# A state-space recurrence inside a vision tower: adding the outflow to the rows in pairs of steps, and the bypass four half steps into a row group

## Chip, cores, metric

One core of one Trainium2 chip runs the whole kernel. The metric is the device time in microseconds of one execution.

## What is computed

64 images of 3 x 96 x 96 are cut into 36 patches each (2,304 tokens), embedded to D = 192, then pass one selective state-space block and one expert block with two-level routing (4 groups of 8 experts, 4 chosen per token). Cut to what matters here, the state-space block is one sequence of steps over the tokens' normed rows x:

```python
bc = x @ W_bc                                  # B_sel, C_sel: 16 values per token
delta = clamp(rms(softplus(x @ W_dt @ W_dtp + b_dt)))
half = 0.5 * delta[..., None] * A
A_bar = (1 + half) / (1 - half)
Bx = sqrt(delta)[..., None] * B_sel / (1 - half) * 0.5 * (x + x_prev)
h = A_bar * h_before + Bx                      # per token: D x 16 states
y = sum_n(C_sel[n] * h[n]) + D_param * x
hidden = hidden + y
```

36 steps of the recurrence, in each of which all 64 images advance by one token.

## The kernel before

The engines have hand-written instruction lists, joined by semaphores. The 36 steps are cut into three row groups q = 0, 1, 2 of STEPS = 12 steps. Each step is two half steps (hh = 0 and 1, each for half of the 16 x 64 states), so a row group has HS = 24 half steps k, and n_ = 24 q + k counts all 72. PAIRS = 6 is the number of pairs of steps in a row group. In each half step n:

- TensorE (loop at L1109) issues `inflow(n+1)` (L1005, the new input times B, 4 matmuls in 8 records), one to four `log_decay` matmuls for the next pair of steps (L989), and `outflow(n-2)` (L1025, the states times C, summed over the states in PSUM bank YB, 4 matmuls in 8 records). Between them stand the matmuls of the row group behind (`back(q-1, k)`: transposes, router) and of the one ahead (`front(q+1, k)`: transposes L902, projections L963).
- ScalarE turns each decay matmul into a decay factor (`decay`, L747, Tanh) and does the activations of `front`, among them its visits to the exponential and logarithm table.
- VectorE (loop at L1429) runs `state(n)`: two additions of the earlier state into PSUM (L1308) and two multiplications by the decay (L1316), on 128x384 each. `inflow(n+1)` waits for `state(n-1)`, `outflow(n-2)` for `state(n-2)`. VectorE also has `emit(step)` (L1326): at the start of every even half step from n = 4 it adds the outflow of step n/2 - 2 out of bank YB to the rows `hb(q)` in SBUF. TensorE's outflow of the next step waits for this addition (semaphore `ye`), since there is room for one step in the bank. `emit` waits for four outflow signals of its step (`y`), the last of which TensorE gives in the half step before.
- `bypass(q)` (L1289 to L1297, operation L1295) adds a term of the current token, ub times a per-row factor cb, to the rows: six operations with both tensor inputs in SBUF, at k = 3 of row group 0 and k = 1 of the others. The first `emit` of a row group waits for it (`fs2`). `columns(q, 1)` (L1176) sets the C matrix of the second half of the group's steps, at k = 2.
- GpSimd builds `b_diag` (L466) for every step and runs the wide operations of `front(q+1, k)`: for q + 1 = 2 `pairs_sum` (L489) at k = 1, `direct_scale` (L501) at k = 2, `direct_add` (L506) at k = 3, `spread_c` (L515) at k = 4, and L546 and L550 at k = 5, which wait for `one_off` (L1199) of VectorE at k = 5.
- `back(q-1, 0)` and `back(q-1, 3)` of VectorE take the statistics of the finished rows; they wait for `ye`.

The states live in a ring of three steps (`s_t[:, step % 3]`), so `state(n)` also waits for `outflow(n-6)`. After the recurrence, `back(2, i)` finishes the last row group. Then a second block matches tokens to blocks of 128 and runs the experts, with gathers and scatters by GpSimd's DMA queue.

Of the kernel before, what the change touches and what calls it, by code (L numbers as in the profile page):

```python
# [11 lines left out]
ALU = mybir.AluOpType  # L12
# [7 lines left out]
D = 192  # L20
# [4 lines left out]
Q = 3  # L25
TP = 128
STEPS = 2 * WP
# [20 lines left out]
def tower(nc, t, out):  # L48
    ctx = ExitStack()
    with ctx:  # L50
# [9 lines left out]
        ps = ctx.enter_context(nc.psum_tensor("ps", [128, 8, 512], F32))  # L60
# [70 lines left out]
        c_diag = sb("c_diag", [128, 2 * WP * 2, 4, 32])  # L131
# [63 lines left out]
        def hb(q):  # L195
            return h2[:, q]
# [640 lines left out]
        def _(pe):  # L837
# [173 lines left out]
            def outflow(k):  # L1011

                step, hh = k // 2, k % 2
                q, tt = step // STEPS, step % STEPS
                th = tt // WP
                pe.wait_ge(s["s"], 2 * (k + 1))
                if hh == 0:
                    if tt % WP == 0:
                        pe.wait_ge(s["cd"], 2 * q + th + 1)
                    if step >= 1:  # L1020
                        pe.wait_ge(s["ye"], step)
                for j2 in range(2):
                    for half in range(2):
                        o = 64 * th + 32 * half
                        last = pe.matmul(ps[o:o + 32, YB, 0:D], c_diag[:, 2 * tt + half, 2 * hh + j2, :],  # L1025
                                         s_t[:, step % 3, hh, half, j2 * D:(j2 + 1) * D],
                                         start=(hh == 0 and j2 == 0), stop=(hh == 1 and j2 == 1), skip_group_check=True)
                        if j2 == 1:
                            last.then_inc(s["y"], 1)
# [79 lines left out]
            for q in range(Q):  # L1109
                for k in range(HS):  # L1110
# [6 lines left out]
                    todo = decays(q, k)  # L1117
                    if todo:
                        log_decay(*todo[0])
                    if n_ >= 2:  # L1120
                        outflow(n_ - 2)
                    if now:
                        embed(*now)
# [17 lines left out]
        def _(dve):  # L1141
# [173 lines left out]
                        dve.wait_ge(s["y"], 2 * (k - 6) + 1 + half)  # L1315
                    dve.tensor_tensor(s_t[:, step % 3, hh, half], parts[half], a_t[:, pair % 2, step % 2, hh, half], ALU.mult).then_inc(s["s"], 1)  # L1316

            def emit(step):

                q, tt = step // STEPS, step % STEPS  # L1320
                th, g = tt // WP, tt % WP
                dve.wait_ge(s["y"], 4 * (step + 1))
                if tt == 0:
                    dve.wait_ge(s["fs2"], q + 1)
                mine = hb(q)[64 * th:64 * th + 64, g, :]
                dve.tensor_tensor(mine, ps[64 * th:64 * th + 64, YB, 0:D], mine, ALU.add).then_inc(s["ye"], 1)  # L1326

            def back(q, i):
                if i in (0, 3):
                    dve.wait_ge(s["ye"], STEPS * (q + 1) - (1 if i == 0 else 0))  # L1330
                    for g in range(i, i + 3):
                        stats(hb(q), 1, g, "st2")
                if i == 3:
# [95 lines left out]
            for q in range(Q):  # L1429
                for k in range(HS):  # L1430
                    n_ = HS * q + k
                    if n_ >= 4 and n_ % 2 == 0:
                        emit(n_ // 2 - 2)
                    done = embeds(q, k - 1)
                    if done:
                        embedded(*done)
                    state(n_)
                    if q == 0 and k < 2:
                        first_rows(k + 1)
                    if k == (3 if q == 0 else 1):  # L1440
                        bypass(q)
                    if k == 2:
                        columns(q, 1)
                    if done:
                        summed(*done)
                    if q > 0:
                        back(q - 1, k)
                    if q + 1 < Q:
                        front(q + 1, k)
            emit(STEPS * Q - 2)  # L1450
            emit(STEPS * Q - 1)
            for i in range(HS):
                back(Q - 1, i)

# [383 lines left out]
```

## Time and profile before

| | us |
|---|---|
| median of 3 runs (lowest, highest) | 994.79 (989.81, 1006.84) |
| the profiled execution | 992.79 |
| its span, first to last instruction | 990.9 |
| TensorE busy | 834.9 (84%) |
| VectorE busy | 339.0 (34%) |
| ScalarE busy | 321.1 (32%) |
| GpSimd busy | 389.4 (39%) |

The span is the profiled execution from its first to its last instruction; 1.9 us of the measured time lie around it. The busy shares are averages over stages of different kinds: until about 384 us the embedding and the recurrence run, until about 465 us the last row group's routing and the matching of tokens, and then the experts, which are mostly TensorE's. The mean granted clock of TensorE is 0.896 of 2.4 GHz.

### The profile page before, as it was taken

How to read it: one execution, taken by the hardware profiler on the slowest of the kernel's cores; microseconds unless marked ns; L12 is line 12 of the kernel's file. 1: busy time of each engine (PE TensorE's matmuls, PEld its weight loads, DVE VectorE, ACT ScalarE, POOL GpSimd, SP SyncE). 2: the span in 40 equal slices, each digit the busy share in tenths (PEclk: the TensorE clock that was granted, in tenths of full speed). 3: DMA queues.
4: the chain of work that ended last, by engine and by line, in shares of the span. 5: the costliest groups of instructions: out<-in, count | busy, mean ns of one | idle time of the engine just before them, and what ended most of it. 6: DMA issues, size and time to landing. Idle time of an engine off the chain costs nothing.

```text
span 990.9 us, 18289 instructions
## 1 busy us (share of the span) xinstructions
PE 834.9 (84%) x5604; PEld 712.5 (72%) x5605; DVE 339.0 (34%) x946; ACT 321.1 (32%) x730; POOL 389.4 (39%) x373
## 2 busy tenths in 40 slices
PE   3877888868798985478899998899999989999993
PEld 3775556645455643356899988899988989989993
DVE  2364654795689694474010100010101100101110
ACT  3646667546533442034122121122211212221220
POOL 5234473254312110023244444455544444535553
PEclk9867989987678998565999998999999999999998
DMA  9602500400122010260242477625265665262224
GB/s 197 144 18 54 130 1 8 96 2 1 23 50 79 1 30 24 52 191 15 73 87 42 91 196 192 144 44 132 42 138 130 140 173 127 49 178 43 43 43 107
DMA packets 63104, 82.42 MB, mean 83 GB/s; under 512 B 8833, under 2 KB 48850, under 8 KB 63026
## 3 DMA queue, kind: packets, MB, share of 16 engines
q1 hardware_dynamic: 45202, 61.76, 23.7%
q0 software_dynamic: 17856, 20.07, 12.5%
q8 instruction: 27, 0.44, 0.2%
q14 instruction: 19, 0.16, 0.1%
HBM read 60.55 MB, written 14.86 MB: 76 GB/s over the span
## 4 chain that ended last, share of the span: by engine, by line
PE 25%; DMA 18%; issue 8%; DVE 3%; ACT 1%; DVEq 1%; POOL 0%; POOLq 0%; ACTq 0%
PE ps L1688 12%; DMA acc_dram<-ys,ixs 11%; DMA xg<-rows_dram,ixg 6%; PE ps L1681 5%; PE ps L1682 5%; DVE same_blk L1551 1%; PE ps L1659 1%; PE ps L1674 1%; DVE is_row L1784 1%; ACT is_blk L1607 1%; PE ps L1675 1%; PE ps L1648 0%; POOL acc_dram L1579 0%; DVE ixs L1810 0%; DVEq L1803 0%
## 5 line engine op out<-in xcount | busy, mean ns | idle before, releaser
L1579 POOL DMA_INDIRECT acc_dram<-ys,ixs x92 | 146.1, 1588 | 247.1 <-DVE ixg L1811 157.1
L1681 PE MATMUL ps<-xa,w1a 128*128 128x128 f32 x1104 | 217.2, 278 | 6.1 <-issue 5.0
L1688 PE MATMUL ps<-w,ht 128*128 128x192 f32 x1104 | 208.3, 341 | 12.6 <-issue 10.5
L1682 PE MATMUL ps<-xb,w1b 65*128 65x128 f32 x1104 | 213.8, 275 | 0.0
L1688 PEld LDWEIGHTS ps<-w,ht 128*128 128x128 f32 x1104 | 186.2, 198 | 21.4 <-issue 21.0
L1637 ACT ACTIVATE ht<-ps 128x768 f32<-128x768 f32 x92 | 74.6, 811 | 389.1 <-PE ps L1682 389.1
L1808 DVE TENSOR_SCALAR ys<-ps,xg 128x192 f32<-128x192 f32 x92 | 38.5, 418 | 463.6 <-PE ps L1688 263.3
L1681 PEld LDWEIGHTS ps<-xa,w1a 128*128 128x128 f32 x1104 | 170.8, 192 | 12.8 <-issue 10.9
L1682 PEld LDWEIGHTS ps<-xb,w1b 65*128 65x128 f32 x1104 | 167.7, 191 | 0.0
L747 ACT ACTIVATE a_t<-ps,cols 128x384 f32<-128x384 f32 x144 | 81.9, 581 | 135.6 <-PE ps L989 133.2
L1558 POOL DMA_INDIRECT xg<-rows_dram,ixg x96 | 95.0, 989 | 34.4 <-issue 28.9
L989 PE MATMUL ps<-l_row,sel 96*128 96x384 f32 x144 | 66.6, 473 | 24.0 <-ACT a_t L747 23.4
L1005 PE MATMUL ps<-u_row,b_diag 64*128 64x192 f32 x576 | 74.9, 384 | 6.6 <-DVE s_t L1316 6.1
L1025 PE MATMUL ps<-s_t,c_diag 128*32 128x192 f32 x576 | 67.3, 360 | 13.1 <-DVE h L1326 13.0
L1308 DVE TENSOR_TENSOR ps<-ps,s_t 128x384 f32<-128x384 f32 x140 | 71.5, 556 | 8.0 <-PE ps L1005 7.5
L1316 DVE TENSOR_TENSOR s_t<-ps,a_t 128x384 f32<-128x384 f32 x144 | 73.0, 547 | 3.7 <-PE ps L1005 3.2
L989 PEld LDWEIGHTS ps<-l_row,sel 96*128 96x128 f32 x144 | 28.8, 203 | 61.9 <-ACT a_t L747 43.1
L466 POOL TENSOR_TENSOR b_diag<-mask,u_row 128x512 f32<-128x512 f32 x36 | 39.2, 1095 | 85.2 <-PE ps L1005 74.5
L1005 PEld LDWEIGHTS ps<-u_row,b_diag 64*128 64x128 f32 x576 | 52.3, 209 | 23.3 <-issue 22.0
L1025 PEld LDWEIGHTS ps<-s_t,c_diag 128*32 128x32 f32 x576 | 30.0, 117 | 36.5 <-issue 23.8
L894 PE MATMUL ps<-w_t,xt 128*128 128x192 f32 x216 | 46.2, 373 | 3.7 <-ACT xt L631 3.7
L894 PEld LDWEIGHTS ps<-w_t,xt 128*128 128x128 f32 x216 | 42.1, 223 | 6.7 <-ACT xt L631 6.4
(232 smaller groups left out, 823.0 us busy)
## 6 DMA issues: line engine op xcount, KB each, us to landing
w<-in_L_ffn_W SPq DMA_DIRECT2D x32, 576.0 KB
w1a<-in_L_ffn_W SPq DMA_DIRECT2D x32, 384.0 KB
x_in<-in_x SPq DMA_DIRECT2D x36, 192.0 KB, 4.6
w1b<-in_L_ffn_W SPq DMA_DIRECT2D x32, 192.0 KB
u_row<-ub SPq DMA_DIRECT2D x14, 156.0 KB, 2.8
rows_dram<-row SPq DMA_DIRECT2D x6, 336.0 KB, 3.8
h<-in_L_tok_pos_emb SPq DMA_DIRECT2D x6, 288.0 KB, 5.6
acc_dram<-h SPq DMA_DIRECT2D x6, 288.0 KB, 3.5
```

The lines of the kernel that those rows point to most:

```text
L747: act.activation(a_t[:, pair % 2, :, hh, half, j2 * D:(j2 + 1) * D], ps[:, decay_bank(pair, c), 0:2 * D].rearrange("p (t d) -> p t d", t=2 ...
L894: last = pe.matmul(ps[:, banks(q, g)[2], 0:D], xt[:, g % 2, j * 128:(j + 1) * 128], w_t[:, j, :], start=(j == 0), stop=(j == NCH - 1), ski ...
L989: pe.matmul(ps[:, decay_bank(pair, c), 0:2 * D], sel[:, 2 * hh + j2, :], l_row[:, half, slot:slot + 2, :].rearrange("p t d -> p (t d)"), s ...
L1005: last = pe.matmul(ps[:, 2 * hh + half, j2 * D:(j2 + 1) * D], b_diag[r, step % BDR, 8 * (2 * hh + j2):8 * (2 * hh + j2) + 8, :].rearrange( ...
L1025: last = pe.matmul(ps[o:o + 32, YB, 0:D], c_diag[:, 2 * tt + half, 2 * hh + j2, :], s_t[:, step % 3, hh, half, j2 * D:(j2 + 1) * D], start ...
L1316: dve.tensor_tensor(s_t[:, step % 3, hh, half], parts[half], a_t[:, pair % 2, step % 2, hh, half], ALU.mult).then_inc(s["s"], 1)
L1558: pool.indirect_dma_start(xg[:, j, :], None, rows_dram, bass.IndirectOffsetOnAxis(ixg[:, j:j + 1], 0))\
L1579: pool.indirect_dma_start(acc_dram, bass.IndirectOffsetOnAxis(ixs[:, j:j + 1], 0), ys[:, j, :], None, compute_op=ALU.add).then_inc(s["adde ...
L1637: act.activation(ht[:, j % 2, :].rearrange("p (b m) -> p b m", b=2), ps[:, b:b + 2, 0:MH], ACT.Gelu)\
L1681: pe.matmul(dst, w1a[:, k, c * 128:(c + 1) * 128], xa[:, x, :], start=True, stop=False)
L1682: last = pe.matmul(dst, w1b[:, k, c * 128:(c + 1) * 128], xb[:, x, :], start=False, stop=True)
L1688: last = pe.matmul(ps[:, b, 0:D], ht[:, x, c * BLK:(c + 1) * BLK], w2[:, k, c, :], start=(c == 0), stop=(c == MC - 1))
```

## The change

Bank YB takes two steps side by side: step s writes the columns (s % 2) * 192 to (s % 2 + 1) * 192. `emit` takes a pair of steps and adds 384 columns to two rows of each token group by one operation; it runs at half steps n with n % 4 = 2, from n = 6, behind `state(n)`. `outflow` waits for `ye` only at the first half of an even step. TensorE issues no outflow at n % 4 = 2 and two at n % 4 = 3; the other half steps are as before. `bypass` moves to k = 5 in every row group and `columns(q, 1)` to k = 4. The statistics' waits count pairs.

```diff
@@ TensorE, outflow(k)
-                    if step >= 1:
-                        pe.wait_ge(s["ye"], step)
+                    if step >= 2 and step % 2 == 0:
+                        pe.wait_ge(s["ye"], step // 2)
...
-                        last = pe.matmul(ps[o:o + 32, YB, 0:D], c_diag[:, 2 * tt + half, 2 * hh + j2, :],
+                        last = pe.matmul(ps[o:o + 32, YB, step % 2 * D:(step % 2 + 1) * D], c_diag[:, 2 * tt + half, 2 * hh + j2, :],
@@ TensorE, loop over half steps
-                    if n_ >= 2:
+                    if n_ >= 3 and n_ % 4 == 3:
+                        outflow(n_ - 3)
+                    if n_ >= 2 and n_ % 4 != 2:
                         outflow(n_ - 2)
@@ VectorE, emit
-            def emit(step):
-                q, tt = step // STEPS, step % STEPS
+            def emit(pair):
+                q, tt = pair // PAIRS, 2 * (pair % PAIRS)
                 th, g = tt // WP, tt % WP
-                dve.wait_ge(s["y"], 4 * (step + 1))
+                dve.wait_ge(s["y"], 8 * (pair + 1))
...
-                mine = hb(q)[64 * th:64 * th + 64, g, :]
-                dve.tensor_tensor(mine, ps[64 * th:64 * th + 64, YB, 0:D], mine, ALU.add).then_inc(s["ye"], 1)
+                mine = hb(q)[64 * th:64 * th + 64, g:g + 2, :]
+                dve.tensor_tensor(mine, ps[64 * th:64 * th + 64, YB, 0:2 * D].rearrange("p (g d) -> p g d", g=2), mine, ALU.add).then_inc(s["ye"], 1)
@@ VectorE, back(q, i)
-                    dve.wait_ge(s["ye"], STEPS * (q + 1) - (1 if i == 0 else 0))
+                    dve.wait_ge(s["ye"], PAIRS * (q + 1) - (1 if i == 0 else 0))
@@ VectorE, loop over half steps
-                    if n_ >= 4 and n_ % 2 == 0:
-                        emit(n_ // 2 - 2)
...
                     state(n_)
                     if q == 0 and k < 2:
                         first_rows(k + 1)
-                    if k == (3 if q == 0 else 1):
+                    if k == 5:
                         bypass(q)
-                    if k == 2:
+                    if n_ >= 6 and n_ % 4 == 2:
+                        emit((n_ - 6) // 4)
+                    if k == 4:
                         columns(q, 1)
...
-            emit(STEPS * Q - 2)
-            emit(STEPS * Q - 1)
+            emit(PAIRS * Q - 1)
```

## Rows read from the trace of the kernel before

**Rows 1.** Windows: start:end, length, busy us of each engine, clock, DMA.
```profile
200.00:300.00 100.00, 78.50 (x456) 50.57 (x456) 72.36 (x148) 46.43 (x103) 36.91 (x33) 0.76 0.09 19
...
465.00:991.00 526.00, 480.02 (x3507) 459.00 (x3505) 49.61 (x277) 106.91 (x279) 241.03 (x188) 0.97 0.47 105
```

**Rows 2.** Waits, 90 to 430 us: who for whom, total us, times, longest.
```profile
DVE h L1326 <- PE ps L1025: 35.2, 20, 3.9
...
PE ps L989 <- ACT a_t L747: 23.2, 18, 6.5
...
PE ps L1025 <- DVE h L1326: 13.0, 5, 7.4
...
PE ps L1005 <- DVE s_t L1316: 6.1, 9, 1.8
```

**Rows 3.** Timeline of VectorE, 196 to 212 us: start, length, instruction.
```profile
198.88 10.77 DVE L1295 SCALAR_TENSOR_TENSOR h<-ub,cb,h 128x192 f32<-128x192 f32 x6
209.69 0.36 DVE L1326 TENSOR_TENSOR h<-ps,h 64x192 f32<-64x192 f32 x1
```

**Rows 4.** Timeline of GpSimd in the same stretch.
```profile
202.58 2.72 POOL L501 TENSOR_TENSOR work<-xn_all,dpar 128x1152 f32<-128x1152 f32 x1
205.38 2.61 POOL L506 TENSOR_TENSOR h<-h,work 128x1152 f32<-128x1152 f32 x1
```

**Rows 5.** The bypass's line in row groups 1 and 2: min/median/max ns.
```profile
L1295 DVE SCALAR_TENSOR_TENSOR h<-ub,cb,h x6: 405/1982/2819, 198.9 to 209.3; 128x192 f32<-128x192 f32 x6
...
L1295 DVE SCALAR_TENSOR_TENSOR h<-ub,cb,h x6: 409/414/1212, 310.4 to 312.0; 128x192 f32<-128x192 f32 x6
```

**Rows 6.** Timeline of TensorE: inflow (L1005), outflow (L1025), idle time before in brackets.
```profile
116.67 0.92 PE L1005 MATMUL ps<-u_row,b_diag 64*128 64x192 f32 x8
...
120.57 0.92 PE L1005 MATMUL ps<-u_row,b_diag 64*128 64x192 f32 x8
...
201.52 0.92 PE L1005 MATMUL ps<-u_row,b_diag 64*128 64x192 f32 x8
...
210.20 1.49 PE L1025 MATMUL ps<-s_t,c_diag 128*32 128x192 f32 x8 [7.38 <-DVE h L1326]
...
214.67 0.92 PE L1005 MATMUL ps<-u_row,b_diag 64*128 64x192 f32 x8
...
218.56 0.92 PE L1005 MATMUL ps<-u_row,b_diag 64*128 64x192 f32 x8
...
219.41 0.84 PE L1025 MATMUL ps<-s_t,c_diag 128*32 128x192 f32 x8
220.18 0.92 PE L1005 MATMUL ps<-u_row,b_diag 64*128 64x192 f32 x8
```

**Rows 7.** Timeline of all engines at 219 to 226 us.
```profile
219.82 1.49 POOL L515 TENSOR_TENSOR x_p<-bc,mask_r 128x768 f32<-128x768 f32 x1 [1.60 <-ACT bc L663]
...
225.59 0.69 PE L989 MATMUL ps<-l_row,sel 96*128 96x384 f32 x1 [3.34 <-ACT a_t L747]
```

**Rows 8.** Windows at the start of row group 2.
```profile
310.00:320.00 10.00, 7.92 (x39) 4.22 (x37) 9.62 (x28) 2.33 (x4) 1.77 (x3) 0.66 0.00 0
320.00:330.00 10.00, 9.26 (x72) 5.32 (x71) 8.00 (x18) 6.93 (x14) 3.70 (x5) 1.00 0.01 2
```

**Rows 9.** Timeline of TensorE, the first outflow of row group 2.
```profile
313.77 1.50 PE L1025 MATMUL ps<-s_t,c_diag 128*32 128x192 f32 x8 [1.87 <-DVE h L1326]
```

**Rows 10.** Timeline, 380 to 385 us, the end of the recurrence.
```profile
380.86 1.01 DVE L1316 TENSOR_TENSOR s_t<-ps,a_t 128x384 f32<-128x384 f32 x2
...
382.41 1.50 PE L1025 MATMUL ps<-s_t,c_diag 128*32 128x192 f32 x16 [2.87 <-DVE h L1326]
383.95 0.36 DVE L1326 TENSOR_TENSOR h<-ps,h 64x192 f32<-64x192 f32 x1 [1.69 <-PE ps L1025]
```

**Rows 11.** The additions into the rows, two sizes: min/median/max ns.
```profile
L1326 DVE TENSOR_TENSOR h<-ps,h x36: 317/355/361, 104.1 to 383.9; 64x192 f32<-64x192 f32 x36
...
L1346 DVE TENSOR_TENSOR h<-ps,h x9: 557/558/558, 296.6 to 415.9; 128x384 f32<-128x384 f32 x9
```

## The prediction, before the result was known

> **What bounds the kernel now.** I read the page first: a span of 990.9 us in an execution of 992.8 us. The windows come next. From about 60 to 384 us the recurrence runs, 72 half steps; from 465 us to the end the expert stage runs, TensorE busy 480 of 526 us [rows 1]. The change touches no instruction of the expert stage or of the block matching before it, so only the first 384 us can move. Inside them no engine is full on average: from 200 to 300 us TensorE is busy 78.5 us, VectorE 72.4 us, and the granted clock is 0.76 of 2.4 GHz, so a good part of this stretch runs at 1.2 GHz [rows 1].
>
> The list of waits says who holds whom. VectorE waits 35.2 us ahead of the outflow additions (L1326) for TensorE's outflow. That looks like the prize, but VectorE's idle time is only worth something where TensorE then waits for VectorE. TensorE waits 13.0 us in all for L1326, in five places, the longest 7.4 us, and 6.1 us for the state update L1316; it waits 23.2 us for ScalarE's decay (L747), which the change leaves alone [rows 2]. So 13.0 + 6.1 = 19.1 us is the idle time that VectorE causes.
>
> Where does the 7.4 us come from? The timeline of VectorE shows it: the six bypass operations L1295 of row group 1 (the loop's q = 1) hold VectorE for 10.77 us from 198.88, and the outflow addition behind them starts only at 209.69 [rows 3]. Six such operations have a median of 1,982 ns there and a longest of 2,819 ns; in group 2 five of six are near 414 ns and one took 1,212 ns [rows 5]. What differs is GpSimd: in the same microseconds it runs its 128x1152 operations L501 (2.72 us) and L506 (2.61 us), end to end until 208 us [rows 4]. The longest bypass operation is as long as one of those. The operation is not slow, it waits. The Trainium skill ("SBUF — State Buffer", Who interferes with whom) says that a DVE instruction with two SBUF inputs contends with a GpSimd instruction that reads SBUF, and that the later one fully blocks; both inputs of L1295 are in SBUF, and the rows agree.
>
> **The change, part by part.** n is the half step over all groups (24 q + k).
>
> A. Bypass of q = 1 moved from k = 1 to k = 5. GpSimd's three wide operations are issued at k = 1, 2, 3 and stay there, so they no longer stand against it. TensorE had inflow 27 done at 202.4, then waited for the addition until 210.20, ran inflow 28 at 214.67, inflow 29 at 218.56, inflow 30 at 220.18 [rows 6]. Without the block VectorE takes state 26 at about 199 and state 27 behind inflow 27. TensorE's own pace in half steps with one block of projection matmuls (L963) is that of q = 0: 120.57 - 116.67 = 3.90 us [rows 6]. So inflow 28 comes at 201.52 + 3.9 = 205.4, 9.3 us earlier. The next half step now holds two outflow halves, which is one more: 8 records of L1025, 0.84 us at full clock (1.49 at half clock, right after the long wait) [rows 6]. 205.4 + 3.9 + 0.84 = 210.1, against 218.56: 8.4 us earlier. Inflow 30 follows as before by 1.6 us. The gain that stays is 8.2 us, after 0.2 for gaps. The bypass lands behind state 29, about 213 us, and costs 6 x 0.414 = 2.5 us. What hides it: TensorE waits 3.34 us for ScalarE (a table load and the next decay) shortly afterwards, at 225.59 before, near 217 now [rows 7]. If that cover were gone, the price is 2.5 us. Queued behind the bypass are L1199 and, through it, GpSimd's next six operations; these are late by 2.5 us against the shifted rest. Bounds of A: 9.3 above, 8.2 - 2.5 = 5.7 below.
>
> B. Bypass of q = 2 moved likewise, and the c_diag columns (L1176) from k = 2 to k = 4 with it. At 310 to 320 us VectorE is busy 9.62 of 10 us, at 320 to 330 us 8.00 [rows 8]. The six operations hold it from 310.4 to 313.2 (312.0 + 1.2) [rows 5], and TensorE waits 1.87 us for the addition behind them, then works at 1.2 GHz: its 8 records of L1025 take 1.50 us [rows 9]. Taking them out of a full stretch saves 2.8; putting 2.5 us into a stretch that has 2.0 us per 10 free costs something back, but TensorE is the later engine there and VectorE may be one half step (some 2.4 us) behind before it is felt. I take 2.5 us. Bounds: 0 (all given back) and 6.5 (2.8, 0.36 for the addition, 0.55 for the columns, and 2.7 us of slow clock that the idle time set off).
>
> C. 36 additions of 64x192, median 355 ns, become 18 of 64x384. The same operation over two rows per partition, PSUM in, is L1346 at 558 ns (on 128 partitions) [rows 11]. 36 x 0.355 - 18 x 0.558 = 12.8 - 10.0 = 2.7 us off VectorE. It counts only where VectorE is last. Most of the nine waits of TensorE for L1316 [rows 2] lie in the second half of row group 2, with 8 of the 36 additions: 8/36 of 2.7 is 0.6 us. Bounds 0 and 2.7. The waits in these additions (35.2 us) are worth nothing elsewhere.
>
> D. Two steps in one bank, and outflow later by one half step for even steps. The TensorE instructions are the same 288 calls. One half step in four has none, the next has two, and the inflow behind the double one is late by 0.84 us at full clock, 1.50 at half. What hides it: VectorE still has the earlier inflow to work on, about 2 us of state update. Cost 0; if uncovered, 18 x 0.84 = 15.1 us (27.0 us at half clock). The addition now stands behind the state update of n = 4p + 6, and the outflow it waits for was issued one half step earlier, so it waits for nothing.
>
> E. The end. Before, outflow 70 and 71 could not start until the addition of step 34, at 382.41, and ended 1.50 us later; the last addition ran at 383.95 + 0.36 = 384.3 [rows 10]. Now outflow 70 runs alone before, outflow 71 starts when state 71 is done (380.86 + 1.01 = 381.87), 0.84, 0.2 of handover, 0.56: 383.5. Gain 0.9 us (0.8 to 1.0, all serial).
>
> F. Row group 0: the bypass moves from k = 3 to k = 5, where VectorE idles in front of L1326 anyway. TensorE waits for ScalarE and not for VectorE. 0, bounds -1 and +1.
>
> G. Clock. Slow pieces elsewhere may come or go when the pattern of work moves; 200 to 300 us ran at 0.76. I take 0, bounds of 4 us either way (a 10 us stretch at half clock holds work that takes some 5.5 us at full clock).
>
> Sum: 8.2 + 2.5 + 0.6 + 0.9 = 12.2 us. 992.8 - 12.2 = **980.6 us**. The profiled execution stands 2.0 us below the median of the runs shown (994.8), and the three runs spread over 17 us, all of which I put on the expert stage.
>
> **Rivals.**
> 1. The clock follows. With TensorE's longest idle time gone, slow pieces of 200 to 300 us go too: A at 9.3, B at 6.5, C and F partly (1.0), E 0.9, clock 4: about 21.7 us, 971 us. For it: L1025 took 1.50 us right after both idle times [rows 6, 9]. Against: other idle times with their slow pieces (3.34 us for ScalarE) stay.
> 2. The bypass meets GpSimd again at k = 5. The candidates are L515 (1.49 us), which waits for the same ScalarE evictions [rows 7], a b_diag operation and the short centring. L546 can't be one, it waits for L1199 behind the bypass. One or two waits of up to 1.5 us, and one for the moved columns against L506 or the b_diag behind it: some 4 us of VectorE time, mostly uncovered after the 2.5: 12.2 - 4 = 8.2, 984.6 us; with B lost too, 987 us. By the rule named above (the later of the two fully blocks, each for a whole instruction) the same sum comes out; what decides is only which microsecond L515 falls in.
> 3. It does nothing that counts: the 8 us are swallowed by something not moved, a DMA landing or ScalarE's chain of decays. TensorE waits for ScalarE in 18 places [rows 2]. Against: these waits are in program order behind the stalled work, so they move with it. Left are E, C and part of B: 3 us, 990 us.
> 4. Slower: the doubled outflow. If VectorE or a decay is waiting for the inflow behind each doubled half step, 18 x 0.84 = 15.1 to 18 x 1.50 = 27.0 us are added: 980.6 + 15.1 = 995.7 to 1,007.6 us. It decides from the point at which VectorE has less than 0.84 us of state update left when the double begins. Against: one inflow always stands ahead, worth 2 us of VectorE work.
>
> **Chances.** The forecast (975 to 987) 0.57; rival 1 (below 975) 0.18; rival 2 (beyond 984, up to 988) 0.10; rival 3 (988 to 994) 0.10; rival 4 0.05. Two per cent of 994.8 is 19.9 us, about what a measurement of this kernel can tell: faster by more needs 974.9 or less, which is rival 1 and a lucky set of runs, 0.18; slower by more is the upper part of rival 4, 0.03; within two per cent 0.79. The range that leaves out half of rival 1, the far end of rival 3 and all of rival 4 (0.09 + 0.03 + 0.05) is 970 to 992; the forecast's own is 975 to 987.
>
> **What would show it.** In the trace after: L1295 of q = 1 in 2.5 to 4 us (A; 7 or more is rival 2); inflow 29 near 210 us; no TensorE wait for the outflow addition over 1 us; 18 additions of 64x384 near 0.56 us; idle of VectorE ahead of them under 5 us in all; the recurrence's last addition at about 372 us instead of 384. TensorE idle ahead of L1005 that grew by more than 5 us would be rival 4. I am wrong if the recurrence ends at the old time, or if the time moves from 465 us on.

## The result, and the profile after

| | us |
|---|---|
| before, median of 19 runs (lowest, highest) | 994.66 (985.52, 1007.1) |
| after, median of 19 runs | 989.64 (983.76, 993.9) |
| ratio, with its 95% interval | 0.9947 [0.9925, 0.997] |
| profiled execution after (before 992.79) | 987.14 |
| length of the recurrence (defined below): before, after | 289.8, 288.1 |

The changed kernel is 5.0 us faster, by the interval 3.0 to 7.5 us (0.3 to 0.75% of 994.66); 12.2 were forecast. Measured again beside the last experiments it came to 990.19 against 990.68, ratio 0.9987 [0.9948, 1.0026], an interval that also holds 1, no gain. The last row of the table leaves out what the change can't touch: it goes from the start of inflow 3 (94.53 us before, 94.07 after) to the end of the last addition (384.31 before, 382.20 after). I call this stretch "the recurrence" from here on. By this measure 1.7 us were won. The rest behind it took 606.6 us before and 602.8 after. Nothing in it was changed but the count that two waits ask for, it took 604.6 us when the changed kernel was profiled again, and in the profiles of the kernels below it lies between 600.1 and 606.2 us with one exception (612.7), so its 3.8 us say nothing. Where the timed gain beyond 1.7 us comes from is therefore not shown. The repeated profile of the changed kernel has 288.0 us of recurrence (95.28 to 383.27), so for an unchanged program it can agree to 0.1 us.

The recurrence as one window (columns as in [rows 1]), first before, then after:

```profile
94.53:384.31 289.78, 242.62 (x1609) 159.38 (x1608) 209.77 (x469) 146.41 (x309) 96.54 (x95) 0.88 0.17 41
```

```profile
94.07:382.20 288.13, 246.33 (x1609) 163.89 (x1608) 197.46 (x451) 146.29 (x309) 96.09 (x95) 0.86 0.18 41
```

TensorE has the same 1,609 records in both. Its idle time, the length less its busy time, fell from 47.2 to 41.8 us. Its busy time for the same instructions rose from 242.6 to 246.3 us, at a granted clock of 0.86 instead of 0.88. So 5.4 us of idle time went, and 3.7 of them came back as slower matmuls. This split, idle and busy, is used for the experiments too.

The page after; the columns of its groups are busy us and mean ns, then idle time ahead, in all and by its main releaser:

```profile
span 985.0 us, 18248 instructions
...
L989 PE MATMUL ps<-l_row,sel 96*128 96x384 f32 x144 | 67.7, 482 | 30.0 <-ACT a_t L747 29.6
...
L1310 DVE TENSOR_TENSOR ps<-ps,s_t 128x384 f32<-128x384 f32 x140 | 71.7, 557 | 37.5 <-PE ps L1005 37.2
```

The waits from 90 to 430 us, as [rows 2] (us, times, longest):

```profile
DVE ps L1310 <- PE ps L1005: 37.2, 26, 2.8
...
PE ps L989 <- ACT a_t L747: 29.3, 28, 4.4
...
PE ps L1005 <- DVE s_t L1318: 4.6, 7, 0.9
...
PE ps L1025 <- DVE h L1328: 2.1, 1, 2.1
...
DVE h L1328 <- PE ps L1025: 1.9, 2, 1.0
```

TensorE's wait for the outflow addition fell from 13.0 to 2.1 us and VectorE's for the outflow from 35.2 to 1.9: both of the waits that the change aims at are gone but for these two remnants. But VectorE now waits 37.2 us for the inflow, where before it waited 7.5:

```profile
DVE ps L1308 <- PE ps L1005: 7.5, 8, 1.8
```

And TensorE's wait for ScalarE's decay, which I had called untouched, rose from 23.2 us in 18 places to 29.3 in 28.

The moved bypass and the additions, by line (min/median/max ns), as [rows 5, 11]:

```profile
L1297 DVE SCALAR_TENSOR_TENSOR h<-ub,cb,h x18: 405/409/411, 109.4 to 320.0; 128x192 f32<-128x192 f32 x18
...
L1328 DVE TENSOR_TENSOR h<-ps,h x18: 535/555/561, 113.7 to 381.6; 64x384 f32<-64x384 f32 x18
```

All eighteen bypass operations take their short time; none meets GpSimd. Windows of the three row groups (length, busy us of PE, PEld, DVE, ACT and POOL, granted clock), first before:

```profile
94.00:197.00 103.00, 88.32 (x602) 61.54 (x601) 63.49 (x150) 65.70 (x139) 45.58 (x48) 0.95 0.28 65
197.00:303.00 106.00, 84.18 (x499) 54.11 (x496) 78.26 (x159) 49.70 (x112) 39.11 (x34) 0.77 0.10 21
303.00:378.00 75.00, 67.65 (x481) 41.76 (x481) 63.46 (x153) 31.02 (x61) 11.84 (x13) 0.93 0.12 32
```

and after:

```profile
94.00:197.00 103.00, 86.07 (x565) 60.44 (x565) 60.81 (x137) 62.97 (x133) 45.09 (x48) 0.90 0.28 63
197.00:303.00 106.00, 91.00 (x546) 59.57 (x547) 72.59 (x163) 53.94 (x119) 38.90 (x34) 0.77 0.14 30
303.00:378.00 75.00, 66.46 (x469) 41.89 (x467) 60.90 (x146) 29.38 (x58) 12.10 (x13) 0.91 0.09 24
```

The gain and the loss are in different places. In the first window TensorE gets through fewer instructions after (565 against 602) at a lower clock; in the second, where the long bypass was, it gets through more (546 against 499). Row group by row group, cut at the starts of inflow 24 and 48, the recurrence took 98.8, 111.5 and 79.5 us before and 103.4, 105.3 and 79.4 after.

Where the extra waits come from is seen in one half step of row group 0 with n % 4 = 2, on TensorE's timeline. Before:

```profile
112.16 0.92 PE L1005 MATMUL ps<-u_row,b_diag 64*128 64x192 f32 x8
113.01 0.44 PE L989 MATMUL ps<-l_row,sel 96*128 96x384 f32 x1
113.39 0.84 PE L1025 MATMUL ps<-s_t,c_diag 128*32 128x192 f32 x8
114.34 0.44 PE L989 MATMUL ps<-l_row,sel 96*128 96x384 f32 x1
```

After, the same half step and the decay behind it:

```profile
113.67 0.92 PE L1005 MATMUL ps<-u_row,b_diag 64*128 64x192 f32 x8
114.53 0.44 PE L989 MATMUL ps<-l_row,sel 96*128 96x384 f32 x1
...
115.85 0.44 PE L989 MATMUL ps<-l_row,sel 96*128 96x384 f32 x1 [0.89 <-ACT a_t L747]
```

Within a row group all decay matmuls write one PSUM bank, so the second of two has to wait until ScalarE has read the first: matmul, activation, next matmul, some 1.1 to 1.3 us from start to start. The outflow's 0.84 us stood in that gap. With the outflow moved into the next half step the gap is bare, and mostly 0.67 us long. The extra waits lie where this says they should: of TensorE's waits ahead of L989, 9 of 18 stand at n % 4 = 2 before, and 20 of 28 after.

### The profile page after: what moved, and what is told of

It reads as the page before. It is cut to its first block, busy times and chain, and to the rows that moved or that the text cites. A ratio compares the mean times of both kernels' runs of the same rounds, so it can differ in the third digit from the quotient of the medians.

```text
span 985.0 us, 18248 instructions
## 1 busy us (share of the span) xinstructions
PE 835.2 (85%) x5604; PEld 711.8 (72%) x5605; DVE 326.5 (33%) x928; ACT 320.8 (33%) x730; POOL 388.9 (39%) x373
## 4 chain that ended last, share of the span: by engine, by line
PE 28%; DMA 16%; issue 7%; DVE 3%; ACT 1%; DVEq 0%; POOLq 0%; POOL 0%; ACTq 0%
DMA acc_dram<-ys,ixs 13%; PE ps L1689 12%; PE ps L1682 7%; PE ps L1683 6%; DMA xg<-rows_dram,ixg 4%; DVE same_blk L1552 1%; PE ps L1660 1%; PE ps L1675 1%; DVE is_row L1785 1%; PE ps L1676 1%; ACT is_blk L1608 1%; PE ps L1649 0%; DVE ixs L1811 0%; ACT ht L1638 0%; POOL acc_dram L1580 0%
## 5 line engine op out<-in xcount | busy, mean ns | idle before, releaser
L1689 PE MATMUL ps<-w,ht 128*128 128x192 f32 x1104 | 202.3, 334 | 9.6 <-ACT ht L1638 4.1
L1689 PEld LDWEIGHTS ps<-w,ht 128*128 128x128 f32 x1104 | 181.0, 193 | 18.9 <-issue 18.3
L989 PE MATMUL ps<-l_row,sel 96*128 96x384 f32 x144 | 67.7, 482 | 30.0 <-ACT a_t L747 29.6
L1310 DVE TENSOR_TENSOR ps<-ps,s_t 128x384 f32<-128x384 f32 x140 | 71.7, 557 | 37.5 <-PE ps L1005 37.2
L1005 PE MATMUL ps<-u_row,b_diag 64*128 64x192 f32 x576 | 76.8, 392 | 5.0 <-DVE s_t L1318 4.6
L989 PEld LDWEIGHTS ps<-l_row,sel 96*128 96x128 f32 x144 | 29.3, 207 | 66.2 <-ACT a_t L747 47.9
L1005 PEld LDWEIGHTS ps<-u_row,b_diag 64*128 64x128 f32 x576 | 53.9, 215 | 22.3 <-issue 20.2
L1025 PE MATMUL ps<-s_t,c_diag 128*32 128x192 f32 x576 | 66.8, 373 | 2.1 <-DVE h L1328 2.1
L1025 PEld LDWEIGHTS ps<-s_t,c_diag 128*32 128x32 f32 x576 | 33.1, 123 | 26.1 <-issue 9.6
## 6 DMA issues: line engine op xcount, KB each, us to landing
h<-in_L_tok_pos_emb SPq DMA_DIRECT2D x6, 288.0 KB, 5.6
acc_dram<-h SPq DMA_DIRECT2D x6, 288.0 KB, 3.5
```

What stands on the lines that cost most here:

```text
L989: pe.matmul(ps[:, decay_bank(pair, c), 0:2 * D], sel[:, 2 * hh + j2, :], l_row[:, half, slot:slot + 2, :].rearrange("p t d -> p (t d)"), s ...
L1005: last = pe.matmul(ps[:, 2 * hh + half, j2 * D:(j2 + 1) * D], b_diag[r, step % BDR, 8 * (2 * hh + j2):8 * (2 * hh + j2) + 8, :].rearrange( ...
L1025: last = pe.matmul(ps[o:o + 32, YB, step % 2 * D:(step % 2 + 1) * D], c_diag[:, 2 * tt + half, 2 * hh + j2, :], s_t[:, step % 3, hh, half, ...
L1689: last = pe.matmul(ps[:, b, 0:D], ht[:, x, c * BLK:(c + 1) * BLK], w2[:, k, c, :], start=(c == 0), stop=(c == MC - 1))
```

## Experiments

The theory after the result: the moves (A, B) bring about what was forecast, and the pairing costs some 6 us, because the outflow no longer covers ScalarE's round between two decay matmuls. The rivals: the pairing costs nothing and A or B fell short; the late or doubled outflow itself costs (rival 4); the clock takes the gain. Ratios are to the kernel before, measured side by side on the same chip.

**The moves without the pairing.** Single-step additions as before; the bypass and columns at k = 5 and 4 in all row groups.

```diff
# bypass(q)
+                dve.wait_ge(s["ye"], STEPS * q + 1)
# emit(step)
                 if tt == 0:
+                    dve.wait_ge(s["fs"], 2 * q + 2)
+                if tt == 1:
                     dve.wait_ge(s["fs2"], ...)
# loop over half steps
-                    if k == (3 if q == 0 else 1):
+                    if k == 5:
                         bypass(q)
-                    if k == 2:
+                    if k == 4:
                         columns(q, 1)
```

> The kernel before with one part of the change alone: the bypass at k = 5 and the columns at k = 4 in every row group; outflow and additions step by step as before (the first addition of a row group waits for GpSimd's addition instead of for the bypass). Theory 1 (the pairing took back what the move gave, because an empty half step leaves TensorE's two decay matmuls with nothing between them): the whole of terms A and B is seen, 8.2 + 2.5 = 10.7 us off 994.7, about 984 us, ratio 0.989; TensorE waits for the outflow addition under 3 us in all (13.0 before); its waits for ScalarE ahead of L989 stay near 18 in number and 23 us. Theory 2 (the move's gain was never there, it is swallowed by later waits): 990 to 995 us, ratio 0.996 to 1.0.

985.96 us, 0.9895 [0.9836, 0.9954]. Its waits:

```profile
PE ps L989 <- ACT a_t L747: 21.8, 17, 5.6
...
PE ps L1025 <- DVE h L1329: 4.8, 4, 2.9
```

As expected, the waits for the decay are those of before; those for the addition are 4.8 us, not under 3. But the recurrence takes 288.1 us (92.93 to 381.05), no less than in the changed kernel: TensorE's idle time is lower (37.6 us against 41.8), its busy time higher (250.5 against 246.3). Row group 0 alone is slow, 105.9 us at a granted clock of 0.87. So these two traces do not show a price of the pairing on top of the moves, and the two ratios, 0.9895 and 0.9947, have overlapping intervals and were not measured side by side. What the pairing costs has to come from the next runs.

**The pairing without the moves.** Pairs and the late outflow as changed; bypass and columns where they had stood.

```diff
-                    if k == 5:
+                    if k == (3 if q == 0 else 1):
                         bypass(q)
-                    if k == 4:
+                    if k == 2:
                         columns(q, 1)
```

> The changed kernel with the bypass and the columns back at their old half steps (k = 3 or 1, and 2): the pairing alone. Theory 1: slower than before, ten more waits of 0.67 us of TensorE for ScalarE ahead of L989 and only terms C and E (1.5 us) against them: 994.7 + 6.7 - 1.5 = about 1,000 us, ratio 1.005; inflow 28 again near 214 us or later, the bypass of q = 1 again 8 us or more. Theory 2: the pairing is what gained, about 990 us, ratio 0.995.

996.49 us, 1.003 [0.9999, 1.0061], and the recurrence takes 295.9 us (95.51 to 391.42), 6.1 more than before, of which 3.8 are idle and 2.3 busy time of TensorE:

```profile
PE ps L989 <- ACT a_t L747: 29.4, 28, 4.4
...
PE ps L1005 <- DVE s_t L1318: 13.5, 9, 6.1
```

Theory 1 had put it at about 1,000 us and 1.005. The pairing by itself gains nothing and the trace has it lose; the 28 waits come with it and not with the moves. Against the changed kernel (288.1 us) the moves are worth 7.8 us on top of it.

**Cover by the inflow.** At n % 4 = 2 the inflow was issued between the two decay matmuls.

```diff
+                    todo = decays(q, k)
+                    if n_ % 4 == 2 and todo:
+                        log_decay(*todo[0])
                     (inflow)
-                    todo = decays(q, k)
-                    if todo:
+                    if n_ % 4 != 2 and todo:
                         log_decay(*todo[0])
```

> The changed kernel with one edit: in the half steps without outflow (n % 4 = 2) TensorE issues the first decay matmul ahead of the inflow, so that the inflow's 0.92 us stand between the first decay and the second. Theory 1 (lost cover): the 0.67 us waits ahead of L989 in these half steps go, 29.6 us of waiting fall to about 23, and the time falls by 5 to 6 us to 984 us, ratio to before 0.989. Theory 3 (the clock: the changed kernel lost only because its granted clock in 104 to 200 us was 0.89 instead of 0.95, whatever the order): 989 to 990 us, ratio 0.995.

988.92 us, 0.9923 [0.989, 0.9957], and the waits did not fall. The timeline of TensorE shows why:

```profile
116.38 0.44 PE L989 MATMUL ps<-l_row,sel 96*128 96x384 f32 x1 [0.23 <-ACT a_t L747]
116.75 0.92 PE L1005 MATMUL ps<-u_row,b_diag 64*128 64x192 f32 x8
...
118.25 0.44 PE L989 MATMUL ps<-l_row,sel 96*128 96x384 f32 x1 [0.58 <-ACT a_t L747]
```

The inflow had itself covered the round between the last decay of the half step before and this one. One piece of cover moved from one gap to another leaves the count of bare gaps as it was (30.8 us, 28 times). By half steps it is plain: the waits at n % 4 = 2 fell from 20 to 9, the number of before, and those between the inflow of half step n % 4 = 1 and that of n % 4 = 2 rose from 4 to 15. So the expected gain failed, and with it this edit says nothing on what a covered gap is worth; that covers have to be counted over the whole order is read from it afterwards.

**Outflow on time.** Pairs in one bank and one addition for two, but each outflow in its own half step as before; to make this legal the addition stands ahead of `state(n)`.

```diff
-                    if n_ >= 3 and n_ % 4 == 3:
-                        outflow(n_ - 3)
-                    if n_ >= 2 and n_ % 4 != 2:
+                    if n_ >= 2:
                         outflow(n_ - 2)
# VectorE: emit((n_ - 6) // 4) from behind state(n_) to ahead of it
```

> The changed kernel with the outflow on time again, outflow(n-2) in every half step, and the addition of a pair at the start of half step n = 4p + 6, ahead of the state update. TensorE's order is that of before; one addition in two and the moved bypass are that of after. Theory 1: the ten extra waits for ScalarE go, in their place TensorE may wait up to 0.4 us for some of the 18 additions: 984 to 986 us, ratio 0.989 to 0.991. Theory 3: as the changed kernel, 989 to 990 us.

985.23 us, 0.9886 [0.9834, 0.9938]; the recurrence takes 283.5 us (94.62 to 378.10):

```profile
PE ps L989 <- ACT a_t L747: 23.0, 16, 7.3
...
PE ps L1025 <- DVE h L1326: 1.6, 2, 1.3
```

With the outflow back between the decays the waits are 16 and the recurrence is 4.6 us shorter than with the change. Here the clock has no part in it: TensorE's busy time is that of the changed kernel (246.7 us against 246.3), its idle time is 5.0 us less (36.8 against 41.8). The wide addition and the two steps per bank stay, so neither is what costs. The addition's place, ahead of the state update, changed too; no run separates it.

**Outflow late and doubled, decays rearranged.** The outflow stays as changed, one after the other at n % 4 = 3. Of a pair's eight decay matmuls the half step without an outflow issues one instead of two, and the next three, the second of them between the two outflows.

```diff
-... .get((q, k // 4), (0, 2, 4, 6, 8))
+... .get((q, k // 4), (0, 2, 4, 5, 8))
                     if n_ >= 3 and n_ % 4 == 3:
                         outflow(n_ - 3)
+                        if len(todo) > 1 and not now:
+                            log_decay(*todo[1])
+                            first = 2
# the later decay matmuls of the half step start from `first`
```

> The changed kernel with the decay matmuls moved to where outflow stands: one instead of two in the empty half steps (n % 4 = 2) and three in the double ones, one of them between the two outflows (nine of the fifteen pairs, the others keep their numbers). Outflow, additions and bypass are those of the changed kernel. The run before this one moved only the inflow and the waits ahead of L989 stayed at 28: they had gone to the place where the inflow had stood. Theory 1 (what was lost is the cover of a decay's round trip by an outflow): waits ahead of L989 fall from 28 to about 19 and from 29.3 to about 23.5 us, and the time by 5 to 6 us, 984 us, ratio to before 0.989. Theory 4 (the double outflow itself delays the inflow behind it): nothing is gained, the double half step grows further, 989 to 992 us, ratio 0.995 or more.

984.64 us, 0.9951 [0.9919, 0.9983]: the time as expected, but not the ratio of 0.989, since the kernel before had 991.47 us beside it. The recurrence takes 281.8 us (95.34 to 377.16), 6.3 less than with the change:

```profile
PE ps L989 <- ACT a_t L747: 22.7, 19, 4.4
```

The changed kernel had not been measured beside it, so both were then measured side by side:

> The changed kernel itself, on the chip of the next three and beside the same runs of the kernel before, so that the spread decays are compared with it and not across chips. All theories: ratio to before 0.9925 to 0.997, as first measured.

> The changed kernel with the decay matmuls moved to where outflow stands, the same edit as in the run with spread decays: its trace had 19 waits ahead of L989 instead of 28 and 22.7 us instead of 29.3, as theory 1 (lost cover) expected, but the changed kernel was not timed beside it. Theory 1: 5 to 6 us below the changed kernel of this call. Theory 4 (the waits are not on the path): within 2 us of it.

990.19 and 983.99 us: 6.2 us apart, ratios 0.9987 [0.9948, 1.0026] and 0.9939 [0.9907, 0.9971]. The waits and the recurrence repeat, 28 and 288.0 us in the one, 19 and 281.9 (93.40 to 375.30) in the other:

```profile
PE ps L989 <- ACT a_t L747: 29.4, 28, 4.4
```

```profile
PE ps L989 <- ACT a_t L747: 22.7, 19, 4.4
```

(first the changed kernel, then the rearranged one). Nine bare gaps fewer, 6.7 us of waiting for the decay less, 6.1 us of recurrence less. That the two agree is in part chance: TensorE's wait for the state update rose from 4.6 to 7.4 us, so its idle time in all fell by 3.7 us only, and the other 2.4 are busy time (243.7 against 246.1, at 0.87 instead of 0.86). The doubled outflow is still there, so it is not what costs: rival 4 as I had priced it falls.

**Group 1's bypass put back**, at k = 1, all else as changed.

```diff
-                    if k == 5:
+                    if k == (1 if q == 1 else 5):
                         bypass(q)
```

> The changed kernel with the bypass of row group 1 alone back at k = 1. Term A as I had it: the six operations take about 10.8 us again, TensorE waits some 6 to 7 us for a state update, and the time rises by 8 us to 998 us, ratio to before 1.003. If the move in row group 1 is swallowed later: under 992 us.

990.41 us, 1.0017 [0.9985, 1.005]. The block is back, and with it the late inflow:

```profile
203.29 10.75 DVE L1297 SCALAR_TENSOR_TENSOR h<-ub,cb,h 128x192 f32<-128x192 f32 x6
```

```profile
216.05 1.65 PE L1005 MATMUL ps<-u_row,b_diag 64*128 64x192 f32 x8 [6.06 <-DVE s_t L1318]
...
222.73 0.92 PE L1005 MATMUL ps<-u_row,b_diag 64*128 64x192 f32 x8
```

Inflow 29 starts at 222.73 against 214.13 in the changed kernel: 8.6 us, where A had 8.2 to 8.4. At the end of the recurrence only 3.3 of them are left (385.54 against 382.20, from starts 0.05 apart). I had expected 998 us and a ratio of 1.003; the ratio is met. Against the two ratios of the changed kernel, 0.9947 and 0.9987, the times give the move 3 to 7 us, too wide to tell 8 from 3. What gave it back is in the trace: with the block TensorE idles 7.8 us more (49.6 against 41.8) and is busy 4.5 us less (241.9 against 246.3). The changed kernel's granted clock in the window from 197 to 303 us is 0.77 (shown above), here 0.82:

```profile
197.00:303.00 106.00, 83.42 (x528) 54.99 (x524) 78.10 (x159) 51.81 (x115) 39.53 (x34) 0.82 0.10 21
```

**Group 2's bypass put back**, at k = 1, all else as changed.

```diff
-                    if k == 5:
+                    if k == (1 if q == 2 else 5):
                         bypass(q)
```

> The changed kernel with the bypass of row group 2 alone back at k = 1. Term B as I had it: 2.5 us more, 992 us, ratio 0.997, and the first six half steps of row group 2 take 3 us longer. If VectorE's work there is simply moved (all given back by the twelfth half step): as the changed kernel, 989 to 990 us.

993.78 us, 1.0042 [1.0001, 1.0083]. I had expected 992 us at a ratio of 0.997; the move is worth more than B's 2.5 us, but the interval is too wide for a size. That comes from two other traces: with no move the recurrence takes 295.9 us, with those of q = 0 and 2 (the experiment before this) 291.4. Row groups 0 and 1 are as long in both to 0.1 us, and row group 2 shrinks from 83.8 to 79.4 us. So B is about 4.4 us, not 2.5; 3.0 of them are busy time of TensorE (granted clock 0.91 in place of 0.88) and 1.4 idle time.

**GpSimd moved instead of VectorE.** In the kernel before, the three wide operations of row group 2's front each one half step later.

```diff
-                    both=1, scale=2, add=3, one=5, ...
+                    both=2, scale=3, add=4, one=5, ...
```

> The kernel before, with GpSimd's three wide operations (L489, L501, L506) for row group 2 one half step later each (k = 2, 3, 4 instead of 1, 2, 3) and the bypass where it was, at k = 1. If the bypass waits for GpSimd's use of SBUF, it takes 2.5 to 4 us instead of 10.8 with no edit to it, TensorE's wait of 7.4 us goes to under 2, and the time is 986 to 988 us, ratio 0.993. If the operations are slow for another reason (their place in the row group, the data), they take 10.8 us again and the ratio is 1.0.

998.06 us, 1.0062 [1.0005, 1.0118]: no gain, rather a small loss, whose cause was not followed up. The timelines of VectorE and of GpSimd:

```profile
200.53 7.62 DVE L1295 SCALAR_TENSOR_TENSOR h<-ub,cb,h 128x192 f32<-128x192 f32 x6
```

```profile
200.50 2.63 POOL L489 TENSOR_TENSOR xs<-xn_all 128x1152 f32<-128x1152 f32 x1 [2.75 <-DMA xn_all<-xn_all]
203.08 2.73 POOL L501 TENSOR_TENSOR work<-xn_all,dpar 128x1152 f32<-128x1152 f32 x1
205.78 1.17 POOL L466 TENSOR_TENSOR b_diag<-mask,u_row 128x512 f32<-128x512 f32 x1
```

In the kernel before GpSimd ran these beside the bypass, with L501 and L506 of [rows 4] between and behind them:

```profile
198.86 2.63 POOL L489 TENSOR_TENSOR xs<-xn_all 128x1152 f32<-128x1152 f32 x1 [7.91 <-DMA xn_all<-xn_all]
201.45 1.17 POOL L466 TENSOR_TENSOR b_diag<-mask,u_row 128x512 f32<-128x512 f32 x1
...
207.94 1.17 POOL L466 TENSOR_TENSOR b_diag<-mask,u_row 128x512 f32<-128x512 f32 x1
```

The first of the three starts when a DMA lands, not when its half step comes, so only L506 and one b_diag operation left the bypass. As a remedy it failed: the bypass took 7.62 us and not 2.5 to 4, and TensorE's longest wait for an addition fell to 4.2 us and not below 2. As a measurement of A's cause it fits, operation by operation. The six of the kernel before took 2.82, 1.21, 2.76, 2.76, 1.21 and 0.41 us, beside GpSimd's 2.63, 1.17, 2.72, 2.61 and 1.17; the six of this run took 2.81, 2.77, 1.20 and three times 0.41 us or less, beside 2.63, 2.73 and 1.17; and with none beside them, in the changed kernel, each took 0.41, all six together 2.05 us. So the prediction had the cause, but named only L501 and L506; L489 and the b_diag operations block just as well. The Trainium skill ("SBUF — State Buffer", Who interferes with whom) says that a VectorE instruction with two SBUF inputs contends with a GpSimd instruction that reads SBUF, and calls the ports that they share an exclusive lock. The trace agrees: each bypass operation lasts about as long as the GpSimd operation beside it.

**Two versions for the best.** First the moves in row groups 1 and 2 alone, with single-step additions; second the outflow on time with row group 0's bypass back at k = 3 (columns at 2).

```diff
# first, in the kernel with the moves alone
-                    if k == 5:
+                    if k == (3 if q == 0 else 5):
                         bypass(q)
-                    if k == 4:
+                    if k == (2 if q == 0 else 4):
                         columns(q, 1)
# and the added waits of the bypass and of the first additions for q > 0 alone
# second: the same two lines, in the kernel with the outflow on time
```

> The kernel before with the bypass and the columns moved in row groups 1 and 2 alone; row group 0 and every addition and outflow are as before. In the run that moved them in all three groups, row group 0 (94 to 197 us) ran at a mean granted clock of 0.87 instead of 0.95 and was 7 us longer. Theory 5 (the move in row group 0 buys nothing and, through the clock, costs): row group 0 is as long as before, 98.8 us from inflow 3 to inflow 24, at 0.94 to 0.95, the terms A and B stay, and the time is 980 to 983 us, ratio 0.986. If the clock's drop in row group 0 comes and goes without regard to this edit: 984 to 986 us, as with the move in all groups.

> The kernel with pairs of steps, outflow on time and the addition ahead of the state update, which was the fastest of the first four, with the bypass and columns of row group 0 back at k = 3 and 2. Theory 5: row group 0 shorter by 2 us (101.0 before this edit) and at 0.94 to 0.95, total 2 us less than that kernel's 985, ratio 0.986. If the early slow piece comes from the paired additions themselves: as that kernel, ratio 0.989.

982.28 us, 0.9918 [0.9886, 0.995], and 981.50 us, 0.9902 [0.9869, 0.9935]. Beside them the changed kernel had 990.19 and the kernel before 990.68, so both beat both kernels. Their times are about those expected (980 to 983 and 983 us), their ratios are not the expected 0.986. The first row group's windows, first of the one, then of the other:

```profile
94.00:197.00 103.00, 88.33 (x597) 61.55 (x597) 62.71 (x147) 65.07 (x137) 45.58 (x48) 0.94 0.29 65
```

```profile
94.00:197.00 103.00, 89.77 (x558) 61.52 (x557) 58.97 (x135) 63.26 (x133) 45.49 (x48) 0.87 0.26 59
```

The first takes 280.5 us for the recurrence (95.11 to 375.60), 9.3 less than before, with all of row group 0 as before: 98.9 us at 0.95, where the kernel with the moves in all three groups had 105.9 us at 0.87. The second has a slow row group 0 although its bypass is back: 104.8 us at 0.87, where the kernel with the outflow on time had 101.0 at 0.90. So the same edit, the bypass of row group 0 put back, took 7.0 us off in one kernel and added 3.8 in the other, all of it busy time of TensorE. The bypass's place can shift that clock, but which way depends on what else stands in the order. The second's profiled execution, 986.41 us, was also the slowest of its twelve.

## Where the prediction was right and where it failed

The range (970 to 992), the forecast of "within 2%" and the mechanism of A held; the predicted gain of 12.2 us was more than twice the measured 5.0, and the trace has 1.7 of it. Two terms that stood at 0 make up most of the difference: D, the waits that the moved outflow laid bare (6.1 us), and G, the clock (3.7 us of busy time, within its 4). 12.2 - 6.1 - 3.7 = 2.4 us, against 1.7. Step by step:

- **A, the bypass of q = 1.** Right in cause and in size at its place: 8.6 us at inflow 29 against 8.2 to 8.4. But I let it ride to the end. Less than half arrived (3.3 us), as the stretch behind it ran at a lower clock than with the block in it. That is G, which I had at 0 with 4 us either way. Of the 8.6 - 3.3 = 5.3 us given back, 4.5 are busy time of TensorE for the same instructions; the rest is idle time that opened elsewhere. What made the clock fall there no run shows.
- **B, the bypass of q = 2.** Under-sized: about 4.4 us against 2.5, inside its bounds; 3.0 of it is the clock, which I had only in the upper bound. The moves together, in the traces: 7.8 us on top of the pairing, 9.3 in the kernel that has them in row groups 1 and 2 and nothing else, but only 1.7 in the one that has them in all three groups and nothing else, against 10.7.
- **C, the additions.** 555 ns against 558. No run shows what they were worth. With the outflow on time and the wide additions the ratios were 0.9886 and 0.9902, with single additions 0.9895 and 0.9918: nothing clear of the intervals.
- **D, cost 0. This is the step that failed.** I asked whether VectorE had work while TensorE did a doubled outflow, and no run shows a price of that. I did not ask what the outflow had itself been covering where it stood. It stood between two decay matmuls that need ScalarE in between. Ten more waits, 29.3 - 23.2 = 6.1 us, in the list that I had called untouched by the change. TensorE's timeline of any half step with n % 4 = 2 in the kernel before, read for what stands on both sides of the outflow, would have told it. Giving the gaps their cover by two different means took 4.6 and 6.1 to 6.3 us off the recurrence, and, timed side by side, 6.2 us off the changed kernel (990.19 to 983.99). In the first the clock has no part; in the second 2.4 us are the clock's. The pairing alone lengthened the recurrence by 6.1 us, with E in it; 2.3 of these are busy time, so that D and the clock are not fully separated there either. What is shown is that the late outflow, as it stood between the decays, costs some 5 to 6 us; that all of it is the lost cover is shown for the waits and argued for the time. The two timed gains of the change, 5.0 us and, beside the last experiments, 990.68 - 990.19 = 0.5 us, lie on either side of the traced 1.7.
- **E, the end.** Right. From the end of state 71 to that of the last addition, 2.4 us before and 1.5 after:

```profile
379.64 1.02 DVE L1318 TENSOR_TENSOR s_t<-ps,a_t 128x384 f32<-128x384 f32 x2
...
381.64 0.56 DVE L1328 TENSOR_TENSOR h<-ps,h 64x384 f32<-64x384 f32 x1 [0.97 <-PE ps L1025]
```

- **F, row group 0.** Moving its bypass costs or brings nothing that the times show: with single steps 0.9895 moved and 0.9918 not moved, with pairs 0.9886 and 0.9902, not side by side and with overlapping intervals. In the traces row group 0 shrank by 7.0 us in one pair of kernels and grew by 3.8 in the other when the bypass went back, both outside F's bounds of 1 us. That is an open point, below.
- **The rivals.** Rival 1 (the clock follows) went the other way: 0.77 stayed 0.77 and 0.95 became 0.90. Rival 2 did not come about: each group of six took 2.05 us. Rival 3 (3 us, 990 us) has the nearest number. Its mechanism, that the gain is swallowed by something not moved, is not what happened at the block, but behind it 5.3 of 8.6 us were lost, mostly to the clock. Rival 4 named a decay as one of the things that might wait, and priced it by the doubled outflow, 15.1 us or more; the true price hung on how often two dependent decay matmuls came to stand together.
- **What I had said would show it.** L1297 at 2.05 us, the additions at 0.555 us, VectorE's idle time ahead of them at 1.9 us all came out, the first below the 2.5 to 4 us that I gave; one TensorE wait for an addition is left, 2.1 us where I had allowed 1. Inflow 29 came at 214.13 and not at 210, since row group 0 had grown by 4.7 us (98.8 to 103.4: 2.3 idle, 2.4 busy), and the last addition ended at 382.2 instead of 372. What was missing in that list is TensorE's idle time ahead of L989, the very line on which the change lost.

**Open.** Row group 0 ran at 0.95 before and at 0.85 to 0.90 in every kernel whose order in it was changed. Where several kernels have the same lists in it the traces agree: 103.3 to 103.8 us at 0.90 in the four profiles that have those of the changed kernel, 98.8 to 99.0 us at 0.95 in the three that have those of before. A small edit of VectorE's list alone can shift it, with TensorE's order kept: moving the bypass there gave 105.9 us with single additions, though only 103.8 to 103.4 in the changed kernel. Yet the times do not show it: the kernel with all moves and no pairing had 105.9 us there and is among the best by its ratio, and so is the last one, with 104.8. No run settled why the clock fell there, nor why these times do not follow.

## What to carry to other kernels

Before work is moved out of a slot, look not only at who waits for it, but at what stands on either side of it: if the neighbours are a dependent pair through another engine (here matmul, activation, matmul on one PSUM bank), the work was their cover, and each bare pair costs its round trip less what is left between. Count bare pairs over the whole order before and after; moving cover from one gap to the next changes nothing. A stall removed in mid-stream is worth its size only at its own place: here 8.6 us had become 3.3 at the end of the stage. And when a stage is compared between kernels, split its length into idle and busy time of the bounding engine: in the traces here the same TensorE instructions of the recurrence took from 240.4 to 255.4 us of busy time, a spread wider than the whole forecast, and only the idle part answers a question about waits.

## What the runs showed of the hardware

- The granted clock came out nearly the same in both profiled executions of the two kernels that were profiled twice: over the three windows the changed kernel had 0.90, 0.77, 0.91 and again 0.90, 0.78, 0.91; the one with rearranged decays 0.88, 0.84, 0.91 and 0.88, 0.84, 0.90. Between kernels that differ only in where a few instructions stand it differs more (0.95, 0.77, 0.93 before).
- TensorE's busy time for the recurrence, 1,609 records in each trace, went with it: 240.4 us at 0.90 in the kernel with the moves in row groups 1 and 2, 255.4 us at 0.83 in the last one.
- A VectorE operation on two SBUF tensors that takes 0.41 us alone took 2.76 to 2.82 us beside a GpSimd operation of 2.6 to 2.7 us, and 1.20 or 1.21 beside one of 1.17.
- How many of GpSimd's operations meet the bypass hung on a DMA: L489 started when one had landed, at 198.86 us before and at 200.50 with its half step moved by one, so that moving it in the list did not take it away from the bypass.
